# Output bias of batch 0 as one-row fp32 products on TensorE, Q's decayed biases on ScalarE, and new orders on all engines

### What does this kernel compute?

```python
def attention(x):                       # x is the layer norm of the input
    Q = relu(x @ Wq.T + bq) * decay     # decay = exp(-pos / 512)
    K = relu(x @ Wk.T + bk) * decay
    V = x @ Wv.T + bv
    KV = einsum('bhnd,bhne->bhde', K, V)
    Ksum = K.sum(axis=2)
    Z = 1.0 / (einsum('bhnd,bhd->bhn', Q, Ksum)[..., None] + 1e-6)
    out = einsum('bhnd,bhde->bhne', Q, KV) * Z
    return merge_heads(out) @ Wo.T + bo

def ffn(x):
    hidden = silu(x @ ternary(W_up).T) * (x @ ternary(W_gate).T)
    return hidden @ ternary(W_down).T

x = x + attention(layernorm(x))
x = x + ffn(layernorm(x))
```

### Which lines change?

The output bias of batch 0 is no longer added to x on POOL. Instead `output_bias` starts the accumulation of the attention's output in PSUM with products of a row of ones and the row of the bias, two per bank, four in all; `add_attention` then adds x itself for batch 0. The decayed biases of Q are made on ACT with four scalings, those of K stay on POOL, each with a semaphore of its own. Eight `keep_warm` products go. The orders of all five engines' calls are rearranged; the parts for batch 0 are below, and those of the later batches are of the same kind.

```diff
-            def decay_biases(n):
+            def decay_bk():
 
                 for t in range(T):
-                    last = nc.gpsimd.tensor_scalar(decayed_b[:, t, part(n)], b_all[n], decay[:, t:t + 1], 0.0,
+                    last = nc.gpsimd.tensor_scalar(decayed_b[:, t, part(0)], b_all[0], decay[:, t:t + 1], 0.0,
                                                    ALU.mult, ALU.add)
-                last.then_inc(s_b_decayed, 1)
+                last.then_inc(s_bk_decayed, 1)
...
             def x_and_bias(j, b):
-                if b:
-                    pool.wait_ge(s_resid, (b - 1) * 2 + j + 1)
-                    pool.wait_ge(x_in[b - 1], 16)
-                else:
-                    pool.wait_ge(x0_in[j], 16)
-                    pool.wait_ge(bqo_in, 16)
+                pool.wait_ge(s_resid, (b - 1) * 2 + j + 1)
+                pool.wait_ge(x_in[b - 1], 16)
...
             pool.wait_ge(cst_in, 16)
-            decay_biases(0)
+            decay_bk()
             low_of_weight(0)
             pool.wait_ge(filled, 1)
             rstd_and_shift(0)
-            pool.wait_ge(bqo_in, 16)
-            decay_biases(1)
             low_of_weight(1)
             low_of_k(0, 0)
             low_of_k(1, 0)
             low_of_y(0, 0)
             low_of_y(1, 0)
-            x_and_bias(0, 0)
             low_of_xT(0, 1)
             low_of_xT(1, 1)
             rstd_and_shift(1)
+            round_weight(1, wg_raw)
             round_weight(0, wu_raw)
-            x_and_bias(1, 0)
             low_of_k(0, 1)
-            round_weight(1, wg_raw)
             rstd2_first(0)
             rstd2_first(1)
-            low_of_y(0, 1)
             add_halves_of_k(1)
             low_of_k(1, 1)
             add_pair_of_k(1)
+            low_of_y(0, 1)
             low_of_y(1, 1)
...
+            def decay_bq():
+                act.wait_ge(cst_in, 16)
+                act.wait_ge(bqo_in, 16)
+                for t in range(T):
+                    last = nc.scalar.mul(decayed_b[:, t, part(1)], b_all[1], decay[:, t:t + 1])
+                last.then_inc(s_bq_decayed, 1)
...
             high_of_weight(0)
             high_of_xT0(0)
             high_of_xT0(1)
+            decay_bq()
+            high_of_weight(1)
             high_of_y(0, 0)
-            high_of_weight(1)
             high_of_k(0, 0)
             relu_k(0, 0)
+            sum_abs(0, wu_raw)
             high_of_k(1, 0)
             relu_k(1, 0)
             high_of_y(1, 0)
-            sum_abs(0, wu_raw)
             sum_abs(1, wg_raw)
+            high_of_xT(0, 1)
             copy_ksum(0)
-            high_of_xT(0, 1)
+            copy_kxT(0, 0)
             high_of_xT(1, 1)
-            copy_kxT(0, 0)
             copy_kxT(1, 0)
             sum_abs(2, wd_raw)
             high_of_qz(0, 0)
             high_of_qz(1, 0)
+            scales_of_up()
             high_of_m(0)
             high_of_k(0, 1)
+            norm1(0, 1)
             relu_k(0, 1)
-            norm1(0, 1)
             high_of_k(1, 1)
             sign_weight(0, quT)
             sign_weight(1, qgT)
             high_of_y(0, 1)
             high_of_y2T(0)
-            scales_of_up()
             relu_k(1, 1)
             high_of_y2T(1)
...
             def add_attention(j, b):
-                dve.wait_ge(s_xb, b * 2 + j + 1)
+                if b:
+                    dve.wait_ge(s_xb, (b - 1) * 2 + j + 1)
                 dve.wait_ge(s_attn, b * 2 + j + 1)
+                residual = xb if b else rows(x_all, 0)
                 nc.vector.tensor_tensor(rows(x_all, b)[:, part(j, 2)], out_ps[j][:].rearrange("p (t d) -> p t d", d=D),
-                                        xb[:, part(j, 2)], ALU.add).then_inc(s_resid, 1)
+                                        residual[:, part(j, 2)], ALU.add).then_inc(s_resid, 1)
...
             low_of_xT0(0)
             centre_weight(1)
             norm1_first(0)
+            bias_k(0, 0)
             low_of_xT0(1)
-            bias_k(0, 0)
             bias_k(1, 0)
+            bias_q(0, 0)
             norm1_first(1)
-            bias_q(0, 0)
             bias_q(1, 0)
+            find_scale(0)
             q_times_ksum(0)
             sum_q(0)
+            norm1_stats(1, 1)
             find_z(0)
             norm1_stats(0, 1)
-            norm1_stats(1, 1)
+            find_scale(1)
             norm1_var(1)
             normalise_q(0)
-            find_scale(0)
-            find_scale(1)
             mask_kv(0)
             bias_k(0, 1)
             low_of_qz(0, 0)
             low_of_qz(1, 0)
             low_of_m(0)
-            norm1_stats(0, 2)
             bias_k(1, 1)
             add_attention(0, 0)
             norm2_stats(0, 0)
+            norm2_var_first(0)
             add_attention(1, 0)
-            norm2_var_first(0)
             norm2_stats(1, 0)
             norm2_var_first(1)
             norm2(0, 0)
+            norm1_stats(1, 2)
             norm2(1, 0)
             low_of_y2T(0)
             bias_q(0, 1)
             low_of_y2T(1)
...
+            def output_bias(j):
+
+                pe.wait_ge(s_kxT, DH)
+                pe.wait_ge(filled, 1)
+                pe.wait_ge(bqo_in, 16)
+                for i in range(2):
+                    mm(out_ps[j][:, part(i)], ones[0:1, :], bo_all[0:1, :], start=i == 0, stop=False,
+                       skip_group_check=True)
...
-                    mm(ps, qz_hi[:, h, tok], m_hi[:, h], start=i == 0 and h == 0, stop=False, skip_group_check=True)
+                    mm(ps, qz_hi[:, h, tok], m_hi[:, h], start=b > 0 and i == 0 and h == 0, stop=False, skip_group_check=True)
...
             keep_warm(5)
             pe.wait_ge(mean_filled, 1)
             mean_of_weight(0)
-            keep_warm(2)
+            keep_warm(1)
             pe.wait_ge(cst_in, 16)
             turn_x0(0)
             turn_x0(1)
             mean_of_weight(1)
             project_k(0, 0)
             project_k(1, 0)
-            keep_warm(3, down_ps[1])
             project_q(0, 0)
             project_q(1, 0)
+            sum_scale(0)
             pe.wait_ge(filled, 1)
             sum_k(0)
             high_kx(0, 0)
-            sum_scale(0)
-            keep_warm(2, down_ps[1])
+            keep_warm(1, down_ps[1])
             low_kx(0, 0)
             keep_warm(1, down_ps[1])
             high_kx(1, 0)
             low_kx(1, 0)
             sum_scale(1)
-            keep_warm(2, down_ps[1])
+            project_k(0, 1)
             sum_kv(0)
-            project_k(0, 1)
+            output_bias(1)
+            output_bias(0)
             turn_qz(0, 0)
             turn_qz(1, 0)
             fold_wo(0)
...
             project_q(1, 1)
             keep_warm(1, up_ps[1])
             turn_y2(0)
-            keep_warm(2, up_ps[1])
+            keep_warm(1, up_ps[1])
             turn_y2(1)
-            gate_half(1, 0)
             up_half(1, 0)
             gate_half(0, 0)
             up_half(0, 0)
+            gate_half(1, 0)
             sum_scale(2)
             up_half(0, 1)
             up_half(1, 1)
             gate_half(0, 1)
             gate_half(1, 1)
```

More of the change, by code:

```diff
@@ L240, in preln_block @@
         s_xT0, s_xT_hi, s_xT_lo = sem("xT0_ps"), sem("xT_hi_done"), sem("xT_lo_done")
-        s_b_decayed, s_decayed_rstd = sem("b_decayed"), sem("decayed_rstd_done")
+        s_bk_decayed, s_bq_decayed, s_decayed_rstd = sem("bk_decayed"), sem("bq_decayed"), sem("decayed_rstd_done")
         s_kqps, s_kq = sem("kq_ps"), sem("kq_done")
@@ L494, in _ @@
             add_pair_of_k(1)
+            low_of_y(0, 1)
             low_of_y(1, 1)
+            rstd_and_shift(2)
             low_of_hidden(0, 0)
             low_of_hidden(1, 0)
-            rstd_and_shift(2)
             low_of_xT(0, 2)
             x_and_bias(0, 1)
+            x_and_bias(1, 1)
             low_of_hidden(2, 0)
-            x_and_bias(1, 1)
+            low_of_y(0, 2)
+            low_of_hidden(3, 0)
             low_of_xT(1, 2)
-            low_of_hidden(3, 0)
             low_of_hidden(4, 0)
-            low_of_y(0, 2)
             rstd2_of(1)
             low_of_hidden(5, 0)
-            low_of_y(1, 2)
             low_of_k(0, 2)
+            low_of_k(1, 2)
             add_halves_of_k(2)
             add_pair_of_k(2)
-            low_of_k(1, 2)
+            low_of_y(1, 2)
             low_of_hidden(7, 0)
+            rstd_and_shift(3)
             x_and_bias(0, 2)
-            rstd_and_shift(3)
             low_of_xT(0, 3)
+            low_of_hidden(0, 1)
+            low_of_y(0, 3)
             x_and_bias(1, 2)
-            low_of_hidden(0, 1)
+            low_of_hidden(1, 1)
+            low_of_hidden(2, 1)
             low_of_xT(1, 3)
-            low_of_hidden(1, 1)
             x_and_bias(0, 3)
-            low_of_y(0, 3)
-            x_and_bias(1, 3)
-            low_of_hidden(2, 1)
             rstd2_of(2)
+            low_of_y(1, 3)
             low_of_hidden(3, 1)
@@ L529, in _ @@
             low_of_hidden(4, 1)
```

(265 more changed lines are left out.)

### What does the profiler show before the change?

How to read it: one execution, slowest core, us unless ns; L and a number is a source line. 1 busy time by engine, 2 the same in 40 slices (tenths; PEclk the granted TensorE clock), 3 DMA queues, 4 the chain that set the end, 5 groups by cost and what they waited for, 6 DMA issues and landing times.

```text
span 161.8 us, 2782 instructions
## 1 busy us (share of the span) xinstructions
PE 154.6 (96%) x1006; PEld 113.0 (70%) x1006; DVE 117.4 (73%) x239; ACT 91.6 (57%) x159; POOL 98.5 (61%) x102
## 2 busy tenths in 40 slices
PE   6989899979999999999999999999999999999991
PEld 2679688959776776768678676777778566645780
DVE  0598999999997598838996686379777893336153
ACT  3338976987697904807575238641262564652730
POOL 3699899879329974685956938873041681423700
PEclk9999999999999999999999999999999999999999
DMA  5999980000000000600003000600012024001103
GB/s 160 355 401 423 413 322 6 4 0 0 2 0 6 0 0 0 129 0 4 0 2 130 4 0 0 130 0 4 0 48 82 0 57 79 0 0 72 62 0 130
DMA packets 9373, 12.24 MB, mean 76 GB/s; under 512 B 6672, under 2 KB 6672, under 8 KB 8976
## 3 DMA queue, kind: packets, MB, share of 16 engines
q1 hardware_dynamic: 9360, 12.06, 21.9%
HBM read 8.39 MB, written 2.10 MB: 65 GB/s over the span
## 4 chain that ended last, share of the span: by engine, by line
PE 80%; DVE 12%; POOL 4%; issue 1%; DVEq 1%; ACT 0%; POOLq 0%
PE down L1417 8%; PE gate L1381 8%; PE down L1418 8%; PE up L1381 8%; PE up L1385 8%; PE gate L1385 8%; DVE qz L910 2%; DVE stats L826 2%; PE bank_a L1347 2%; PE down L1443 1%; PE gate L1207 1%; PE bank_b L1364 1%; POOL decayed_b L390 1%; PE bank_b L1360 1%; PE bank_b L1361 1%; PE bank_a L1263 1%
## 5 line engine op out<-in xcount | busy, mean ns | idle before, releaser
L467 POOL TENSOR_TENSOR hid_lo<-hid,hid_hi 128x512 f16<-128x512 f32 x27 | 32.7, 1219 | 37.5 <-ACT hid_hi L654 37.4
L974 DVE SCALAR_TENSOR_TENSOR hid<-silu,hid_scale,gate 128x512 f32<-128x512 f32 x31 | 23.0, 743 | 15.2 <-ACT silu L646 7.8
L646 ACT ACTIVATE silu<-up,up_scale 128x512 f32<-128x512 f32 x32 | 22.0, 686 | 19.9 <-PE up L1385 19.7
L1417 PE MATMUL down<-qdT,hid_hi 128*128 128x256 f16 x120 | 27.9, 273 | 0.0
L1418 PE MATMUL down<-qdT,hid_lo 128*128 128x256 f16 x120 | 27.8, 273 | 0.0
L654 ACT CAST hid_hi<-hid 128x512 f16<-128x512 f32 x31 | 18.9, 616 | 4.4 <-DVE hid L974 2.0
L1417 PEld LDWEIGHTS down<-qdT,hid_hi 128*128 128x128 f16 x120 | 11.7, 98 | 4.0 <-POOL hid_lo L467 0.3
L1418 PEld LDWEIGHTS down<-qdT,hid_lo 128*128 128x128 f16 x120 | 11.8, 98 | 3.3
L841 DVE TENSOR_SCALAR y<-x_all,mv,rstd 128x256 f32<-128x256 f32 x20 | 11.0, 596 | 1.2 <-POOL rstd L401 0.9
L419 POOL TENSOR_TENSOR y_lo<-y,y_hi 128x512 fp32r<-128x512 f32 x8 | 10.8, 1352 | 1.5 <-ACT y_hi L566 1.5
L826 DVE BATCH_NORM_STATS2 stats<-x_all 128x6 f32<-128x256 f32 x32 | 11.4, 412 | 0.1
(11 more groups left out here) (217 smaller groups left out, 391.8 us busy)
## 6 DMA issues: line engine op xcount, KB each, us to landing
xT_raw<-in_xT_dram SPq DMA_DIRECT2D x3, 512.0 KB, 15.2
x_all<-in_x_dram SPq DMA_DIRECT2D x3, 512.0 KB, 15.8
out_dram<-x_all SPq DMA_DIRECT2D x3, 512.0 KB, 2.7
wu_raw<-in_w_up_dram SPq DMA_DIRECT2D x1, 1024.0 KB, 7.1
wg_raw<-in_w_gate_dram SPq DMA_DIRECT2D x1, 1024.0 KB, 9.9
wd_raw<-in_w_down_dram SPq DMA_DIRECT2D x1, 1024.0 KB, 13.4
x_all<-in_x_dram SPq DMA_DIRECT2D x2, 256.0 KB, 4.3
wvo_raw<-in_wvo_dram SPq DMA_DIRECT2D x1, 512.0 KB, 7.9
```

The lines of the kernel that those rows point to most:

```text
L467: nc.gpsimd.tensor_tensor(hid_lo[:, i], hid[:, i], hid_hi[:, i], ALU.subtract).then_inc(s_hid_lo, 1)
L646: nc.scalar.activation(silu[:, e % 2], up_ps[e % 2][:], ACT.Silu, scale=up_scale[:]).then_inc(s_silu, 1)
L974: nc.vector.scalar_tensor_tensor(hid[:, e % HID_BUFS], silu[:, e % 2], hid_scale[:], gate_ps[e % 2][:], ALU.mult, ALU.mult).then_inc(s_hid, 1)
L1417: mm(ps, hid_hi[:, e % HID_BUFS, tok], qdT[:, e], start=e == 0 and (own or t % 2 == 0), stop=False, skip_group_check=True)
```

### What were the times without the change?

| | |
|---|---|
| time, median of 3 (lowest to highest) | 163.49 us (163.16 to 163.52) |
| the profiled execution, time and span | 163.65 us, span 161.8 us |
| PE busy | 154.6 us (96%) |
| DVE busy | 117.4 us (73%) |
| POOL busy | 98.5 us (61%) |
| ACT busy | 91.6 us (57%) |
| chain that ended last | PE 80%, DVE 12%, POOL 4% |
| PE in 40 slices, tenths busy | 6989899979999999999999999999999999999991 |
| granted clock of PE in 40 slices, tenths | 9999999999999999999999999999999999999999 |

### What did the forecast say?

TensorE was taken to bound the kernel from about 37 us on, so the change acts before that. Q turned +1.4 us later, less 0.5 us given back, made +0.9 us: 164.4 us, between 162.4 and 165.8.

### What happened to the run time?

Run time went up by 0.54%.

The kernel takes 164.38 us after the change (median of 6, 164.22 to 164.51), against 163.5 us for the kernel before beside it: a ratio of 1.0054, 95% interval 1.0043 to 1.0065. It is 0.9 us slower.

What follows compares the result with a forecast made beforehand.

Steps and rivals of the forecast that it cites:

- four one-row products on TensorE's path: Directly ahead of the turning of Q: four fp32 products of 256 columns, 0.47 us each, add some 1.9 us.
- The prediction's rival: GpSimd's relief carries through, added products fall into waits, saturated stretch starts about 1 us earlier: 162.4 us; chance of faster 0.30.
- Q turned at about 26.0 us: At the turning of Q on TensorE: about 26.0 us instead of 24.61 us, +1.4 us.
- the saturated stretch: From about 37 us until the last products TensorE runs nearly without a gap, and every product there stays.
- GpSimd's gain is mostly spent in waiting: Before Q's turning: low part of Wq can come about 1.6 us earlier, but the gain mostly goes into waiting.
- The sizes on K: K's second rounding on ACT begins at about 14.6 us, before 13.02 us; K's low half comes over a microsecond later.
- The step that missed: Behind the attention: reordered statistics and variances give back an estimated 0.5 us.

Runs made afterwards that it cites:

- the other try: The changed kernel with ACT's two sums of absolute values, and the products and divisions using them, moved later; 167.72 us, ratio 1.0255.

### Why was the prediction right about the time, and which of its steps missed?

**The main cause: four one-row products on TensorE's path.** The prediction put them at 1.9 us, from the fp32 products of 256 columns that fold Wo, and said that TensorE had little slack ahead of the turning of Q. They took 1.92 us in the chain of the kernel after. Without them (the output bias of batch 0 left out) the changed kernel took 162.95 us instead of 164.38 us, and the kernel before with the products alone rose from 163.57 us to 165.53 us. The prediction's rival, that they fall into the waits which the dropped keep-warm products leave, is wrong: the waits lay between 10 and 20 us, where TensorE's busy time fell from 9.06 to 7.82 us, and the products stand at 24.26 us, where it has none.

That one row costs as much as 128 is seen directly: a record of these products, whose sum runs over one row, took 373 to 399 ns in the mean, and a record of those that fold Wo, of the same width but over 128 rows, 380 to 398 ns. The Trainium skill, in "TensorE: Matmul & The Clock Gate", section "Why this matters for your kernels", says of small products that a single one with 32 rows takes the time of one with 128; the trace agrees, down to one row.

**Q turned at about 26.0 us, the saturated stretch passes it on.** Measured 26.18 us, 24.61 us before: +1.57 us where the prediction had +1.4 us. The prediction named no term for the 0.5 us between its 1.9 us of products and this 1.4 us. The traces show 0.35 us in its place: TensorE was through with what precedes at 24.26 us instead of 24.43 us, and a wait of 0.18 us for VectorE is gone. From the first product of the FFN to the last TensorE has a single gap, of 0.08 us in the kernel before, so the +0.78 us at the start of the FFN is the +0.70 us at its end.

**GpSimd's gain is mostly spent in waiting.** Confirmed: the low part of Wq began 1.44 us earlier (1.6 us predicted), then GpSimd waited 0.76 and 1.64 us for K from ACT. With the decayed biases of Q moved to ACT and nothing else the kernel took 163.42 us against 163.57 us, which the runs don't tell from no change (ratio 0.9981 to 1.0004). The sizes on K were a little too dark: ACT's second rounding of K, which now stands behind a sum of absolute values, began at 14.15 us, not 14.6 us, and the low half of K ended 0.95 us later, not over a microsecond.

**The step that missed: what is given back, and where.** The prediction took 0.5 us off for statistics and variances that are reordered behind the attention. 0.79 us came back (1.57 us late at the turning of Q, 0.78 us at the FFN), and not from there. At VectorE's first addition of the attention the kernel was 1.39 us late; the first 0.18 us came back with the products alone too (1.56 us late at the turning of Q, 1.37 us at that addition). The second half of VectorE's normalisation for the FFN began 1.74 us late, so the reordering lost 0.35 us more: a pair of statistics of a later batch (0.75 us) now stands ahead of it. That half then took 0.72 us instead of 1.69 us, 0.97 us less, because GpSimd no longer makes the low part of y of batch 1 beside it. With that one call put back and the rest of the change kept, the pair took 1.62 us, the FFN began 0.84 us later and the kernel took 165.24 us. From the turning of Q to the FFN it then took 12.26 us, 12.15 us in the kernel before and 11.36 us in the kernel after. So it is luck that the forecast of 164.4 us was met to 0.02 us. The loss up to the turning of Q was 0.17 us larger than forecast, and the gain behind it was 0.29 us larger and had another cause.

**The account.** The products cost 1.4 us in the changed kernel and 2.0 us put alone into the kernel before. All else in the change brings 0.6 us, the difference of 163.57 and 162.95 us, and the moved call of GpSimd is worth 0.86 us. So what is left of the change beside these two costs some 0.2 us by difference; this was not measured on its own.

**What stays open** is why the products cost 0.5 us less in the changed kernel than in the kernel before, and the price of the late low half of K. Two tries to bring it forward, by moving ACT's sum of absolute values behind the second rounding of y, made new waits: in both GpSimd's earlier low parts slowed VectorE's normalisation, and in one TensorE then stood still for 4.70 us ahead of a product over the moved sum.

### What carries over to other kernels?

A bias added by a product of one row isn't free on TensorE: count it as a full product of its columns, and look whether a trace shows TensorE waiting where it could stand. Here no such wait was left: the products start the sums in two banks that the copies of K times x read until 22.12 us, and from 20 us until VectorE's first addition of the attention at 30.98 us TensorE had no gap. When an engine is relieved, look at what releases its next instruction; here GpSimd only waited longer for ACT. Before reordering calls, look for pairs of VectorE and GpSimd instructions that run side by side near the path: moving one call away from VectorE's normalisation was worth 0.86 us, and taking 1.94 us off GpSimd was worth 0.15 us at most, within the noise.

### What did the runs show of the hardware that was not expected?

VectorE's pair of fp32 normalisations of 128x256 took 0.72 us with GpSimd still, 1.62 or 1.69 us beside one subtraction of 128x512 on GpSimd, and 2.62 or 2.65 us beside two of them. Which engine waited went by which had begun first. An instruction of these pairs that began after a subtraction took 1.30 to 1.37 us instead of 0.41 us and ended 0.14 or 0.15 us after it (at 36.04 us in the kernel before, the subtraction at 35.89 us). Where VectorE's instruction had begun first, at 34.36 us in the kernel before and at 15.21 us in the kernel after, it took its 0.41 us, and the subtraction took 1.40 us instead of 1.27 to 1.32 us. The Trainium skill, in "SBUF — State Buffer", section "Terms", says that VectorE and GpSimd share a pair of ports under an exclusive lock and that the loser fully blocks; the traces agree with it, with VectorE the loser where it came second.

TensorE's granted clock fell to the lower level, 0.50, after a wait of 4.70 us on the moved sum of absolute values, and 23 matmul records filled the next 5 us. In the other try it fell to 0.50 at about 28 us, after 6.5 us without a gap; what made it fall there is not shown. With eight keep-warm products fewer, but with no gap longer than 0.93 us from 10 us on, the kernel after kept the upper level throughout.
